# Expert lists in bf16 parts, four gathers ahead of the first scatter, the expert loop written out

**Profile.** The page is one execution under the profiler, slowest core; times in us unless marked ns, Lnnn a source line. Parts: engine busy times, 40 slices in busy tenths (PEclk is TensorE's granted clock), DMA queues, the critical chain, the costliest instruction groups (busy, mean ns, idle before and its releaser), DMA issues.

```text
span 1033.9 us, 17044 instructions
## 1 busy us (share of the span) xinstructions
PE 738.9 (71%) x5754; PEld 423.1 (41%) x5754; DVE 674.8 (65%) x1907; ACT 430.9 (42%) x655; POOL 356.4 (34%) x526
## 2 busy tenths in 40 slices
PE   5628999998999899989875546987166662369861
PEld 4314334443434444443234434665045541246541
DVE  6639799997999799989625764542067567645520
ACT  3611677775777477757661101222133320012220
POOL 6762222222222322232200003787450000027885
PEclk9955999998999899999897557998678675569996
DMA  4730011121111201120017420443410060003432
GB/s 122 168 105 15 32 43 43 43 89 43 42 44 64 68 27 44 61 71 28 12 36 213 161 84 20 85 71 57 67 38 1 0 191 3 0 21 81 73 56 25
DMA packets 65423, 63.25 MB, mean 61 GB/s; under 512 B 7995, under 2 KB 54085, under 8 KB 65349
## 3 DMA queue, kind: packets, MB, share of 16 engines
q1 hardware_dynamic: 54084, 53.89, 17.6%
q0 software_dynamic: 11264, 8.40, 6.1%
HBM read 35.40 MB, written 26.48 MB: 60 GB/s over the span
## 4 chain that ended last, share of the span: by engine, by line
PE 35%; DVE 27%; issue 13%; POOL 12%; DMA 5%; ACT 4%; SPq 2%; DVEq 0%; POOLq 0%; ACTq 0%
DVE blockmax L837 13%; PE ps L1403 11%; PE ps L1387 5%; PE ps L1351 5%; POOL out_dram L716 4%; POOL acc_dram L716 4%; POOL probs L707 3%; DVE over L930 3%; ACT probs L1185 3%; PE ps L1532 2%; PE ps L1491 2%; DMA out_dram<-probs,idx_out 1%; DVE negmax L847 1%; PE ps L1607 1%; SPq L398 1%
## 5 line engine op out<-in xcount | busy, mean ns | idle before, releaser
L837 DVE TENSOR_REDUCE blockmax<-ps 128x4 f32<-128x512 f32 x576 | 359.3, 682 | 58.7 <-PE ps L1351 32.9
L1185 ACT ACTIVATE probs<-ps 128x1024 f32<-128x1024 f32 (+3 forms) x384 | 291.9, 809 | 160.2 <-PE ps L1387 153.7
L1351 PE MATMUL ps<-ka,qa 48*128 48x256 bf16 (+3 forms) x960 | 202.7, 307 | 26.2 <-DMA ka<-k_dram 14.0
L1403 PE MATMUL ps<-probs,vaug 128*32 128x512 f32 (+3 forms) x1536 | 169.0, 512 | 12.4 <-ACT probs L1185 5.6
L544 POOL TENSOR_SCALAR_AFFINE_SELECT probs<-probs 128x512 f32<-128x512 f32 x128 | 81.3, 637 | 276.8 <-ACT probs L1185 276.7
L1387 PE MATMUL ps<-qa,ka 51*128 51x512 bf16 (+3 forms) x768 | 151.2, 337 | 1.8 <-ACT probs L1185 1.4
L707 POOL DMA_INDIRECT probs<-xn_dram,idx x64 | 62.1, 970 | 250.7 <-DVE idx L1017 142.7
L1387 PEld LDWEIGHTS ps<-qa,ka 51*128 51x128 bf16 x768 | 47.1, 94 | 135.8 <-ACT probs L1185 107.4
L1351 PEld LDWEIGHTS ps<-ka,qa 48*128 48x128 bf16 x960 | 82.2, 97 | 47.6 <-DVE blockmax L837 31.5
L1355 PE MATMUL ps<-halves_cut,halves_id 64*128 64x128 bf16 x512 | 99.5, 227 | 0.0
L1357 PE MATMUL ps<-halves_cut,halves_id 64*128 64x64 bf16 x512 | 88.2, 195 | 0.0
(11 more groups left out here) (242 smaller groups left out, 1117.4 us busy)
## 6 DMA issues: line engine op xcount, KB each, us to landing
o_dram<-osum SPq DMA_DIRECT2D x16, 256.0 KB, 2.0
xn_dram<-probs SPq DMA_DIRECT2D x16, 256.0 KB, 2.4
q_dram<-split SPq DMA_DIRECT2D x32, 96.0 KB, 1.8
k_dram<-split SPq DMA_DIRECT2D x32, 96.0 KB, 1.9
qa<-q_dram SPq DMA_DIRECT2D x32, 96.0 KB
ka<-k_dram SPq DMA_DIRECT2D x32, 96.0 KB
V<-wp_dram SPq DMA_DIRECT2D x8, 384.0 KB, 3.2
AO<-wp_dram SPq DMA_DIRECT2D x8, 384.0 KB, 3.2
```

Of the source, the lines that this page charges most:

```text
L837: dve.tensor_reduce(blockmax[c][:, maxima_at(c, n):maxima_at(c, n) + 4], bank.rearrange("p (k c) -> p k c", k=4), AX.X, ALU.max).then_inc( ...
L1185: act.activation(probs[t % NP][:, 2 * pr:2 * pr + 2, off:512], ps[:, 2 * pr:2 * pr + 2, off:512], ACT.Exp, scale=SCALE).then_inc(exp_ok, 1)
L1351: ins = pe.matmul(bank[:, at * P:(at + k) * P], qa[par][mine, jp, qb * P:(qb + 1) * P], ka[par][mine, jp, kb * P:(kb + k) * P], start=True ...
L1403: ins = pe.matmul(ps[32 * j:32 * j + 32, OB, off:512], vaug[g % 2][:, kb, j, V_FROM[c]:V_FROM[c] + 32], probs[t % NP][:, slot, off:512], s ...
```

**Starting point.**

| what | value |
|---|---|
| time, median of 3 runs | 1031.9 us (1028.83 to 1032.97) |
| the profiled execution | 1035.62 us, its span 1033.9 us |
| busy of the span: TensorE, VectorE, ScalarE, GpSimd | 71%, 65%, 42%, 34% |
| mean granted TensorE clock over the span | 0.838 |
| first layer, 660 to 680 us: TensorE, VectorE, GpSimd busy, granted clock | 19.02, 10.09, 15.78 us, 1.00 |
| second layer, 880 to 900 us: TensorE, VectorE, GpSimd busy, granted clock | 4.50, 15.22, 0.00 us, 0.50 |

**Reference program.**

```python
def _L0_ffn_ref(x, Wg, W1, W2, W3):
    ...
    scores = (x_flat @ Wg.T).T
    top_vals, token_idx = jax.lax.top_k(scores, capacity)
    token_w = jax.nn.softmax(top_vals, axis=-1)
    xg = x_flat[token_idx]
    h = jax.nn.silu(jnp.einsum('eic,ehc->eih', xg, W1)) * jnp.einsum('eic,ehc->eih', xg, W3)
    y = jnp.einsum('eih,ech->eic', h, W2) * token_w[..., None]
    out = jnp.zeros_like(x_flat).at[token_idx.reshape(-1)].add(y.reshape(-1, c))
    return out.reshape(b, t, c)
...
    x = x + _L0_attn_a_ref(_layernorm(x, axis=-1), L0_attn_a_qkv_w, L0_attn_a_qkv_b, L0_attn_a_out_w, L0_attn_a_out_b)
    x = x + _L0_ffn_ref(_layernorm(x, axis=-1), L0_ffn_Wg, L0_ffn_W1, L0_ffn_W2, L0_ffn_W3)
    x = x + _L0_attn_b_ref(_layernorm(x, axis=-1), L0_attn_b_gain, L0_attn_b_w_q, L0_attn_b_w_k, L0_attn_b_w_v, L0_attn_b_w_o)
    x = x + _L0_ffn_ref(_layernorm(x, axis=-1), L0_ffn_Wg, L0_ffn_W1, L0_ffn_W2, L0_ffn_W3)
```

**Modification.**

- The product for the lists takes bf16 operands: `chunk_rows` (0 or 1) in place of `in_chunk`, and an expert's rows of `prefix` as a rounded part and the rest, two products added in PSUM. ScalarE makes the f32 `in_chunk` from `chunk_rows` for the weights' product, which stays f32.
- The search's counts are written as bf16 and added up by a bf16 product; the last two sums stay f32.
- Four lists are made ahead, the odd ones of them in other PSUM banks, and VectorE starts on the first half of a list when that half is done. All lists and indices have buffers of their own, so the copy `idx_out` is gone.
- There are four buffers for gathered rows, and GpSimd's order is four gathers, then a scatter and a gather in turn, and four scatters at the end.
- The loops over pairs of experts are written out on all engines.

The diff, cut to its core (lines that are removed are those of the functions above):

```diff
@@ -218,12 +218,13 @@
...
+    own_chunk = sb("own_chunk", [P, E], BF16)
     raw = [over_a(("V", "AO")[h], [6, P]) for h in range(2)]
     wts = [over_a(("V", "AO")[h], [2, 3 * P]) for h in range(2)]
...
     count = sb("count", [P, 3])
+    tally, same_b = sb("tally", [P, 3], BF16), sb("same_b", [P, P], BF16)
     thr = sb("thr", [P, 3], I32)
...
@@ -236,19 +237,20 @@
...
+    prefix_e = [over_a("AO", [2, CH], BF16) for h in range(2)]
     wtok_e = [over_a("AO", [CH]) for h in range(2)]
+    chunk_rows = sb("chunk_rows", [P, 4 * P], BF16)
     beyond, picked = (sb(n, [P, 4, CH], BF16) for n in ("beyond", "picked"))
...
+    local = sb("local", [P, E, 4])
+    idx = sb("idx", [P, 4 * E], U32)
     wsel = sb("wsel", [P, E, 4])
...
+    NX, AHEAD, FIRST = 4, 4, 4
+    xg = [over_a("p1", [4, D]) for i in range(NX)]
     sg = over_a("p0", [2, 512])
...
     ysb = [over_a("p2", [4, D]) for h in range(2)]
+    xgT = over_a("p2", [512])
     taken["p2"] = 0
     xn_of = [over_a(("p2", "p3")[u // 4], [4, D]) for u in range(2 * B)]
...
@@ -276,6 +278,14 @@
...
     ps = nc.alloc_psum_tensor("ps", [P, 8, 512], FP32)
+    def list_rows(e, k):
+        bank = (2, 4)[k // 2] if e < FIRST and e % 2 else (5, 7)[k // 2]
+        return ps[:, bank, (k % 2) * CH:(k % 2 + 1) * CH]
+    def weight_rows(k):
+        return ps[:, (5, 7)[k // 2], (k % 2) * CH:(k % 2 + 1) * CH]
     RING, NRING, OB = 4, 3, 7
...
@@ -700,34 +714,30 @@
                 for h in range(2):
...
+                def gather(e):
+                    gp.wait_ge(f.idx_ok, f.idx_ok_0 + e + 1)
+                    if e >= NX:
+                        gp.wait_ge(f.xg_ps, f.xg_ps_0 + e - NX + 1)
                     gp.nop().then_inc(seen, 1)
                     for k in range(4):
...
+                        gp.indirect_dma_start(xg[e % NX][:, k, :], None, xn_dram,
+                                              bass.IndirectOffsetOnAxis(ap=idx[:, 4 * e + k:4 * e + k + 1], axis=0)
+                                              ).then_inc(f.gath[e % NX], 16)
+                def scatter(e):
                     gp.wait_ge(f.y_sb, f.y_sb_0 + e + 1)
...
                     for k in range(4):
...
+                        gp.indirect_dma_start(accs[l], bass.IndirectOffsetOnAxis(ap=idx[:, 4 * e + k:4 * e + k + 1], axis=0),
+                                              ysb[e % 2][:, k, :], None, compute_op=ALU.add).then_inc(f.scat, 16)
+                for e in range(AHEAD):
+                    gather(e)
+                for e in range(E):
+                    scatter(e)
+                    if e + AHEAD < E:
+                        gather(e + AHEAD)
                 gp.wait_ge(f.scat, f.scat_0 + 64 * E)
...
@@ -928,7 +938,7 @@
...
                     for j in range(3):
...
+                                                accum_out=tally[:, j:j + 1])
                     ins.then_inc(f.cnt_ok, 1)
...
@@ -988,61 +998,60 @@
...
+                dve.scalar_tensor_tensor(chunk_rows[:], slot_row[:], start[:], passed[:], ALU.is_ge,
                                          ALU.subtract).then_inc(f.chunks_ok, 1)
...
+                def rows_of(e):
+                    hi, lo = (prefix_e[e % 2][:, k, :] for k in range(2))
+                    reached(dve, f.prefix_ps, f.prefix_ps_0 + 4 * (e - 1))
+                    dve.tensor_scalar(hi, prefix[:, 1:1 + CH], own_rows[:, e:e + 1], None, ALU.mult).then_inc(f.rows_ok, 1)
+                    dve.wait_ge(f.rows_ok, f.rows_ok_0 + e + 1)
+                    dve.scalar_tensor_tensor(lo, prefix[:, 1:1 + CH], own_rows[:, e:e + 1], hi, ALU.mult,
+                                             ALU.subtract).then_inc(f.prefix_ok, 1)
+                def weights_of(e):
...
+                    dve.tensor_scalar(wtok_e[e % 2][:], wtok[:], own_rows[:, e:e + 1], None, ALU.mult).then_inc(f.wtok_ok, 1)
+                def indices(e):
                     for k in range(4):
...
+                        dve.wait_ge(f.prefix_ps, f.prefix_ps_0 + 4 * e + 2 * (k // 2) + 2)
+                        ins = dve.tensor_scalar(beyond[:, k, :], list_rows(e, k), slot_col[:, k:k + 1], 0.0, ALU.is_le, ALU.add,
+                                                accum_out=local[:, e, k:k + 1])
                     ins.then_inc(f.local_ok, 1)
...
+                    if e == 0:
+                        dve.wait_ge(f.chunks_ps, f.chunks_ps_0 + 1)
+                        link(dve.tensor_copy(chunk_at[:].rearrange("p e k -> p k e"),
+                                             ps[:, 6, 0:4 * E].rearrange("p (k e) -> p k e", k=4)))
+                    dve.tensor_tensor(idx[:, 4 * e:4 * e + 4], local[:, e, :], chunk_at[:, e, :], ALU.add).then_inc(f.idx_ok, 1)
+                def weights(e):
...
                     for k in range(4):
...
+                        ins = dve.scalar_tensor_tensor(picked[:, k, :], slot_row[:, 0:CH], local[:, e, k:k + 1], weight_rows(k),
+                                                       ALU.is_equal, ALU.mult, accum_out=wsel[:, e, k:k + 1])
                     ins.then_inc(f.wsel_ok, 1)
...
+                def gate(e):
                     reached(dve, f.y_ps, f.y_ps_0 + e)
...
                     for a in range(2):
...
+                rows_of(0)
+                rows_of(1)
+                for e in range(FIRST):
+                    indices(e)
+                    if e + 2 < FIRST:
+                        rows_of(e + 2)
...
@@ -1051,27 +1060,20 @@
...
+                weights_of(0)
+                weights_of(1)
+                weights(0)
+                weights(1)
+                for e in range(E):
+                    if e + FIRST < E:
+                        rows_of(e + FIRST)
+                    if e + 2 < E:
+                        weights_of(e + 2)
+                    gate(e)
+                    if e + FIRST < E:
+                        indices(e + FIRST)
+                    if e + 2 < E:
+                        weights(e + 2)
...
@@ -1221,6 +1223,9 @@
...
+                act.wait_ge(f.chunks_ok, f.chunks_ok_0 + 1)
+                act.activation(in_chunk[:], chunk_rows[:], ACT.Copy).then_inc(f.rows_f_ok, 1)
                 def expert(e, h):
...
@@ -1229,18 +1234,15 @@
...
+                    if e >= 2:
                         act.wait_ge(f.scat, f.scat_0 + (e - 1) * 64)
                     for k in range(4):
...
+                                             scale=wsel[:, e, k:k + 1])
                     ins.then_inc(f.y_sb, 1)
...
+                for e in range(E):
+                    expert(e, e % 2)
...
@@ -1488,6 +1490,8 @@
                 def total(value):
                     pe.wait_ge(f.cnt_ok, f.cnt_ok_0 + value)
+                    if not isinstance(value, int) or value < 18:
+                        return pe.matmul(ps[:, 6, 0:3], same_b[:], tally[:], start=True, stop=True)
                     return pe.matmul(ps[:, 6, 0:3], same[:], count[:], start=True, stop=True)
...
@@ -1522,30 +1526,30 @@
...
+                def prefixes(e):
...
                     for k in range(4):
...
+                        for part in range(2):
+                            ins = pe.matmul(list_rows(e, k), chunk_rows[:, k * P:(k + 1) * P], prefix_e[e % 2][:, part, :],
+                                            start=(part == 0), stop=(part == 1))
+                        ins.then_inc(f.prefix_ps, 1)
+                def token_weights(e):
...
                     for k in range(4):
...
+                        ins = pe.matmul(weight_rows(k), in_chunk[:, k * P:(k + 1) * P], wtok_e[e % 2][:], start=True, stop=True)
                     ins.then_inc(f.wtok_ps, 1)
...
+                def hidden(e):
+                    h = e % 2
+                    pe.wait_ge(f.gath[e % NX], f.gath_0 + (e // NX + 1) * 64)
                     reached(pe, f.xg_sb, f.xg_sb_0 + e)
                     for k in range(4):
...
+                        ins = pe.transpose(ps[:, 0, k * P:(k + 1) * P], xg[e % NX][:, k, :], ident[:])
                     ins.then_inc(f.xg_ps, 1)
...
+                    pe.wait_ge(f.w_in[h], f.w_in_0 + (e // 2 + 1) * 16)
                     pe.wait_ge(f.xg_sb, f.xg_sb_0 + e + 1)
...
@@ -1564,33 +1568,33 @@
...
+                prefixes(0)
                 for k in range(4):
...
+                    ins = pe.matmul(ps[:, 6, k * E:(k + 1) * E], chunk_rows[:, k * P:(k + 1) * P], own_chunk[:], start=True, stop=True)
                 ins.then_inc(f.chunks_ps, 1)
...
+                prefixes(1)
+                for e in range(2, FIRST):
+                    pe.wait_ge(f.local_ok, f.local_ok_0 + e - 1)
+                    prefixes(e)
                 total(19).then_inc(f.cnt_ps, 1)
...
+                pe.wait_ge(f.rows_f_ok, f.rows_f_ok_0 + 1)
+                pe.wait_ge(f.local_ok, f.local_ok_0 + FIRST)
+                token_weights(0)
                 pe.wait_ge(f.wsel_ok, f.wsel_ok_0 + 1)
...
+                token_weights(1)
+                for e in range(E):
+                    hidden(e)
```

(75 more changed lines are left out.)

47 lines of the change are left out of this document (removed).

**Estimate beforehand.** GpSimd's queue was taken to set the end of an expert stage. Front and tail, 7.7 us a layer or 15.4 for both, plus 7.5 for the counts gave 22.9 us less, so 1009 us, range 998 to 1020.

**Outcome.** The kernel now needs 2.8% less time.

The changed kernel took 1004.6 us (median of 4 runs, 1002.7 to 1005.3) against 1031.2 us (1028.8 to 1033.0) of the kernel before beside it: a ratio of 0.972, 95% interval 0.970 to 0.975, or 26.6 us less. Measured again later, beside the kernel before, it was 0.971 (0.964 to 0.979). The profiled execution after took 1004.86 us, its span is 1003.1 us.

What follows compares the result with a forecast made beforehand.

Steps and rivals of the forecast that it cites:

- The search: Searches of both layers: the product of counts as one bf16 pass saves 0.3 us a round, 7.5 us over 25 rounds.
- The first scatter: Front of each expert layer: the first scatter no longer waits for the third gather; 5 us sooner, hardly more.
- The lists' product in bf16: Ahead of the first scatter: eight bf16 passes take 1.7 to 2.7 us, not 3.75; lists one to two microseconds sooner each.
- The second VectorE operation of each list: Making of the lists on VectorE: the added operation costs little, off the chain; no size given.
- The tail: Behind the first scatter: one gather fewer remains, one more scatter follows a scatter; 2.7 us less a layer.
- The other side: Expert stages: lighter list products may leave TensorE at the lower clock; 45 us more, 1054 us; chance of slower 0.06.
- The written-out code: Loops over pairs of experts, written out: costs little, off the chain; no size given.

**Why the prediction was right, and where its steps missed.**

The main causes of the measured 26.6 us lie in the two expert layers: the profiled executions show 25.1 us less there, 9.5 in the searches (2.9 and 6.6), 9.3 between the end of a search and the first scatter (4.7 and 4.6), and 6.3 between the first and the last scatter (3.0 and 3.2). The forecast was 22.9 us less, 1009 us with a range of 998 to 1020, and the time was 1004.6.

- **The search, forecast 7.5 us, measured 9.5.** The mechanism held: one bf16 pass in place of two f32 ones shortens each round. The size was off: a round fell by 0.40 us, from 2.68 to 2.28, not by 0.3, since the product of counts went from 0.60 to 0.19 us. In the second layer 17 rounds gave 6.6 us. The first layer gave 2.9, about seven rounds' worth where eight were forecast. The rest went into waiting for the expert weights' loads, as forecast: during that search TensorE waited 4.6 us for them before and 8.6 us after. With f32 counts put back in the changed kernel the searches grew by 2.4 and 6.3 us; with bf16 counts alone in the kernel before they fell by 3.6 and 5.8 us and the time by 11.8 us.
- **The first scatter, forecast 5 us sooner in each layer, measured 4.7 and 4.6.** Half of its reason held. The scatter no longer waits for the third gather: the first expert's output was ready 38.6 us after the search before and 38.1 after, but the scatter started at 43.6 before, behind that gather, and at 38.9 after. It is not the fourth gather that does this: with three gathers ahead in place of four, and four lists, the first scatter came at 39.1 us. That the early third list does it is read from these waits; no run makes that list early and changes nothing else. The other half failed: that the scatter would come no earlier because four lists stand ahead of the first weights. Four lists ended sooner after the search (16.8 us) than two did before (19.0), and in the first layer the weights' products began 2.4 us sooner. But TensorE's clock had fallen by then, the second of those products took 3.78 us instead of 1.99, and most of the gain was gone. With TensorE kept busy by extra products both took 1.97 and 1.99 us and the first scatter came 3.6 us sooner in both layers, which shows it. That the number still held is partly luck: a gain that the step denied and a loss to the clock that the sum left out came out nearly even.
- **The lists' product in bf16, forecast one to two microseconds sooner a list.** Its eight passes shrank as estimated, 3.75 to 1.86 us at the low clock, though the 337 ns that the estimate took for 512 bf16 columns are a mean over products of 128 to 512 columns. What this paid is not shown. With f32 lists put back, one profiled execution had the first scatter 1.3 us sooner in one layer and 3.1 us later in the other, and the unaltered changed kernel itself varies by 2.9 us in that second layer; the other four executions with f32 lists took 8 us longer and have no profile. Four f32 lists that overlap ended 17.7 and 19.7 us after the search, about when two ended that ran one after the other (19.0), so the overlap is a large part of what made four fit. The second VectorE operation of each list was forecast to lie off the chain. It lay on it: ahead of the first weights VectorE paces the lists, and each of these operations holds it 0.4 us there, four times a layer.
- **The tail, behind the first scatter, forecast 2.7 us a layer, measured 3.0 and 3.2.** One gather fewer remains there, at the price of one more scatter that waits for a scatter (2.44 to 2.62 us). With three gathers ahead in place of four exactly this went back: 3.0 and 3.2 us.
- **The other side, lighter lists leaving TensorE at the lower clock,** was priced at 45 us, as if GpSimd's 12.64 us stretched with TensorE's products. It did happen, for one weights' product in each layer, at 1.8 and 1.4 us, and in a second profile also for the first expert's hidden products in the second layer, where the first scatter came 2.9 us later. In the scatters' steady stretch (660 to 700 us) it did not: the granted clock was 1.00 there, and GpSimd's pace did not change.
- **The written-out code** showed no effect where it could be read: a scatter and a gather took 12.64 us before and 12.63 after. No run undoes it by itself.

What the sum did not hold is 5 us in the second attention, whose code is unchanged: in the profile of before a pair of its steps took 10.3 us (4.0 and 6.3), in that of after mostly 8.6 (4.0 and 4.6). With it goes TensorE's granted clock, between 0.72 and 0.96 in these steps before and at 1.00 after. It does not belong to the rewritten expert stage: the kernel before with only the counts in bf16 took 101.9 us there, and the changed kernel with extra products in TensorE's idle stretches 106.8. Of eight profiled executions five took 102 us, all with bf16 counts; both kernels with f32 counts took 107, and so did one with bf16 counts. Whether the counts, so far ahead of that stage, have any part in it stays open, and so does how much of it is in the 26.6 us between the medians. Nor did the sum hold 1 us more behind the last scatter, seen in all six profiles with the new expert stage and not explained.

**What to carry to other kernels.**

Where one queue of fixed-cost operations bounds a stage, look at what it does before its first result and behind its last: work that is independent of the results (here lists and gathers) belongs into the idle stretch at the front, and each operation moved there has to be netted against the waits that it used to hide at the end (here 5.1 us moved, 2.1 us of that given back). A product made cheaper is worth its full time only where its round waits for it; on a stage with idle stretches, ask also at which clock the next product on the chain will then run. When stages that a change does not touch differ by 5 us between executions, compare landmarks of the touched stages before medians.

**What the runs showed of the hardware.**

TensorE's clock settled in one of two ways in the second attention, with the same instructions. TensorE's timeline there, the query and key passes of two steps in the kernel before, then in the kernel after:

```profile
767.87 3.25 PE L1607 MATMUL ps<-wbT,xnT 128*128 128x256 f32 x8
...
772.28 1.89 PE L1607 MATMUL ps<-wbT,xnT 128*128 128x256 f32 x8
```

```profile
755.23 1.89 PE L1611 MATMUL ps<-wbT,xnT 128*128 128x256 f32 x8
...
759.30 1.89 PE L1611 MATMUL ps<-wbT,xnT 128*128 128x256 f32 x8
```

Before, the eight passes take 3.25 and 1.89 us in turn: in each second step, after 2.3 to 3.1 us of waiting for VectorE, TensorE's transposes and these passes run at the low clock, end late, and make the others wait. After, they take 1.89 us each, TensorE waits 2.0 us or less between steps in the middle of the stage, and its granted clock stays at 1.00 from 753 to 783 us, where before it went between 0.72 and 0.96 from 760 to 800. The Trainium skill tells of such an alternation in a kernel whose bursts of products are parted by waits for transfers (TensorE: Matmul & The Clock Gate, section HAM oscillation — how this bites in real kernels); here the waits are for VectorE, and the stage takes 107 us in place of 102.

A product's time also went with the work ahead of it. In the new expert stage, first layer, the second weights' product took 1.99 us with f32 counts in one profile, and 3.78 and 3.66 us with bf16 counts in the two profiles of the changed kernel. In the kernel before it took 1.99 us with either kind of counts. Why the lighter counts go with the low clock in the new stage is not shown.
